# Graph layer and routed feed-forward: order of the last placement, counting of stores, batch sizes and root of the final combination

## The diff under test

Four things. (1) The add of the second bias for one step, which stood before the last tile's `place`, now stands behind it. (2) `STORED_BEHIND` goes from 1 to 0: SyncE, at the end of step s, waits for the store of step s-3, which it issued in that same step, and no longer for that of step s-4. (3) The combination runs in batches of 1, 2, 4 and then six times 7 tiles, where it ran in seven batches of 7. (4) The root takes a first guess refined by one cubic and one quadratic iteration instead of three quadratic ones, and the rows' scaling is interleaved with it.

```diff
-GUESS = 0x5F3759DF - (1 << 22) - (1 << 31)
+E_SIZES = [1, 2, 4, 7, 7, 7, 7, 7, 7]
+GUESS = 0x5F3759DF - (1 << 22)
...
-STORED_BEHIND = 1
+STORED_BEHIND = 0
 SEEN_STORED = MIXED_STEPS - RING - STORED_BEHIND
...
+        gam15 = x_c[0]
...
                 if t >= 2:
                     place(t - 2, counted)
+                if t == TILES + 1:
+                    add_b2(a - 3)
...
-                if b is not None and b >= 2:
+                if b is not None and b >= 2 and t != TILES:
                     add_b2(b - 2)
...
-            def root_of(tiles):
+            def emit(tiles):
                 n, a = len(tiles), tiles[0]
                 h, i, y, u = var_half[:, 0:n], guess_i[:, 0:n], root[:, 0:n], root_a[:, 0:n]
+                rows_left = list(enumerate(tiles))
+
+                def rows_scaled(m):
+                    for j, t in rows_left[0:m]:
+                        v.scalar_tensor_tensor(y_e[t % E_BUFS][0], y_e[t % E_BUFS][0], mv_e[:, j, 0:1], gam15[:, :],
+                                               ALU.subtract, ALU.mult)
+                    del rows_left[0:m]
+                    dve.drain()
+
                 v.scalar_tensor_tensor(h, mv_e[:, 0:n, 1], 0.5, eps_half[:, a:a + n], ALU.mult, ALU.add)
-                dve.drain()
+                rows_scaled(1)
                 v.tensor_scalar(i, h.bitcast(I32), 1, None, ALU.arith_shift_right)
-                dve.drain()
+                rows_scaled(1)
                 v.tensor_scalar(y.bitcast(I32), i, -1.0, float(GUESS), ALU.mult, ALU.add)
-                dve.drain()
-                for _ in range(3):
-                    v.tensor_tensor(u, y, y, ALU.mult)
-                    dve.drain()
-                    v.tensor_tensor(u, u, h, ALU.mult)
-                    dve.drain()
-                    v.scalar_tensor_tensor(y, u, -1.5, y, ALU.add, ALU.mult)
-                    dve.drain()
-
-            def emit(tiles):
-                for j, t in enumerate(tiles):
-                    v.scalar_tensor_tensor(y_e[t % E_BUFS][0], y_e[t % E_BUFS][0], mv_e[:, j, 0:1], gam[:, :],
-                                           ALU.subtract, ALU.mult)
-                root_of(tiles)
+                rows_scaled(1)
+                v.tensor_tensor(u, y, y, ALU.mult)
+                rows_scaled(1)
+                v.tensor_tensor(u, u, h, ALU.mult)
+                rows_scaled(1)
+                v.scalar_tensor_tensor(u, u, -5.0 / 3, u, ALU.add, ALU.mult)
+                rows_scaled(1)
+                v.scalar_tensor_tensor(y, u, 1.25, y, ALU.add, ALU.mult)
+                rows_scaled(n)
+                v.tensor_tensor(u, y, y, ALU.mult)
+                dve.drain()
+                v.scalar_tensor_tensor(u, u, 2.25, h, ALU.mult, ALU.mult)
+                dve.drain()
+                v.scalar_tensor_tensor(y, u, -1.5, y, ALU.add, ALU.mult)
+                dve.drain()
                 for j, t in enumerate(tiles):
                     v.scalar_tensor_tensor(res[t], y_e[t % E_BUFS][0], root[:, j:j + 1], res[t], ALU.mult, ALU.add
                                            ).then_inc(o_ready, 1)
 
-            for a in range(0, TILES, E_TILES):
-                tiles = range(a, min(a + E_TILES, TILES))
+            v.tensor_scalar(gam15[:, :], gam, -1.5, None, ALU.mult)
+            for m, n in enumerate(E_SIZES):
+                tiles = range(sum(E_SIZES[:m]), sum(E_SIZES[:m]) + n)
                 mix(tiles)
                 emit(tiles)
```

More of the change, by code:

```diff
@@ L78 @@
 E_TILES = 7
-GUESS = 0x5F3759DF - (1 << 22) - (1 << 31)
+E_SIZES = [1, 2, 4, 7, 7, 7, 7, 7, 7]
+assert sum(E_SIZES) == TILES
+GUESS = 0x5F3759DF - (1 << 22)
 MIXED_STEPS = 2 * (TILES + 2 - MIX_FROM)
@@ L1325, in mix @@
                 dve.drain()
-            def root_of(tiles):
+            def emit(tiles):
                 n, a = len(tiles), tiles[0]
                 h, i, y, u = var_half[:, 0:n], guess_i[:, 0:n], root[:, 0:n], root_a[:, 0:n]
-                v.scalar_tensor_tensor(h, mv_e[:, 0:n, 1], 0.5, eps_half[:, a:a + n], ALU.mult, ALU.add)
+                rows_left = list(enumerate(tiles))
[5 more added lines that the diff above has]
+                    dve.drain()
+                v.scalar_tensor_tensor(h, mv_e[:, 0:n, 1], 0.5, eps_half[:, a:a + n], ALU.mult, ALU.add)
+                rows_scaled(1)
+                v.tensor_scalar(i, h.bitcast(I32), 1, None, ALU.arith_shift_right)
+                rows_scaled(1)
+                v.tensor_scalar(y.bitcast(I32), i, -1.0, float(GUESS), ALU.mult, ALU.add)
+                rows_scaled(1)
[8 more added lines that the diff above has]
+                v.tensor_tensor(u, y, y, ALU.mult)
@@ L1332, in root_of @@
                 dve.drain()
-                v.tensor_scalar(i, h.bitcast(I32), 1, None, ALU.arith_shift_right)
+                v.scalar_tensor_tensor(u, u, 2.25, h, ALU.mult, ALU.mult)
                 dve.drain()
-                v.tensor_scalar(y.bitcast(I32), i, -1.0, float(GUESS), ALU.mult, ALU.add)
+                v.scalar_tensor_tensor(y, u, -1.5, y, ALU.add, ALU.mult)
                 dve.drain()
-                for _ in range(3):
-                    v.tensor_tensor(u, y, y, ALU.mult)
-                    dve.drain()
-                    v.tensor_tensor(u, u, h, ALU.mult)
-                    dve.drain()
-                    v.scalar_tensor_tensor(y, u, -1.5, y, ALU.add, ALU.mult)
-                    dve.drain()
```

## The program it belongs to

```
x   = x + relu(segment_sum(norm * (LN(x) @ W[type])[src], dst) + LN(x) @ loop + bias)   # 6250 nodes, 106250 edges, width 256
xn  = LN(x)
top = top_k(xn @ gate_w + gate_b, 2);  p = softmax(top)                # 16 experts
moe = sum_k p_k * (relu(xn @ w1[e_k] + b1[e_k]) @ w2[e_k] + b2[e_k])   # 256 -> 512 -> 256
y   = xn + moe
out = x + (y - mean(y)) / sqrt(var(y) + 1e-5) * gamma + beta
```

## The kernel as it stood

| | us |
|---|---|
| median of three runs | 1526.63 |
| profiled execution, device time | 1528.78 |
| its span | 1526.9 |
| PE busy | 1295.0 (85%) |
| DVE busy | 846.8 (55%) |
| POOL busy | 1033.1 (68%) |

### Profiler output for the unedited kernel

One profiled execution on the slowest core, in us unless ns is written; L12 is line 12 of the kernel. 1 busy time (PEld: TensorE's weight loads), 2 busy tenths in 40 slices (PEclk: granted clock), 3 DMA queues, 4 the chain that ended last, 5 costly groups with the idle time before them and its releaser, 6 DMA issues.

```text
span 1526.9 us, 32826 instructions
## 1 busy us (share of the span) xinstructions
PE 1295.0 (85%) x8459; PEld 1176.1 (77%) x8459; DVE 846.8 (55%) x3843; ACT 301.5 (20%) x885; POOL 1033.1 (68%) x1069
## 2 busy tenths in 40 slices
PE   4667878787799989999898999999899997899991
PEld 3456767666688889888888989888888887788880
DVE  6625554555545555556465455555555553407998
ACT  3510000000012211112121211111111111334330
POOL 3267777777777777777777777777777772027771
PEclk9779779687889999999999999999999998999995
DMA  8264443434477777777777777777777774899995
GB/s 346 100 210 116 124 125 106 136 112 125 149 229 232 241 233 251 249 238 233 237 238 235 232 237 248 260 222 246 226 245 239 245 237 121 264 363 393 386 370 192
DMA packets 167535, 343.31 MB, mean 225 GB/s; under 512 B 41129, under 2 KB 103602, under 8 KB 167218
## 3 DMA queue, kind: packets, MB, share of 16 engines
q0 software_dynamic: 49728, 135.86, 29.1%
q10 hardware_dynamic: 50544, 121.06, 23.4%
q1 hardware_dynamic: 67074, 84.23, 15.9%
HBM read 285.05 MB, written 55.55 MB: 223 GB/s over the span
## 4 chain that ended last, share of the span: by engine, by line
PE 32%; POOL 24%; issue 16%; DVE 13%; DMA 7%; DVEq 4%; ACT 1%; POOLq 1%; SPq 1%; ACTq 0%
POOL rows_all L602 20%; PE bank L1443 8%; PE bank L1487 7%; PE bank L1531 6%; PE bank L1545 5%; DMA rows_r<-xn_d,idx_r 3%; POOL disp_d L622 2%; PE bank L1484 2%; DVEq L419 2%; PE bank L1366 2%; DMA disp_d<-yo 1%; POOL rows_r L610 1%; DMA xn_d<-xnT_all 1%; DVE xnT_all L1351 1%; DVE st_e L1321 1%
## 5 line engine op out<-in xcount | busy, mean ns | idle before, releaser
L602 POOL DMA_INDIRECT rows_all<-xn_d,idx_h x784 | 756.9, 965 | 245.1 <-issue 241.1
L1443 PE MATMUL bank<-hot_all,rows_all 128*128 128x128 f32 x3136 | 403.2, 282 | 28.9 <-DMA rows_all<-xn_d,idx_h 28.7
L1443 PEld LDWEIGHTS bank<-hot_all,rows_all 128*128 128x128 f32 x3136 | 376.3, 194 | 41.7 <-DMA rows_all<-xn_d,idx_h 21.3
L1531 PE MATMUL bank<-xdT,w_all 128*128 128x128 f32 x1808 | 231.6, 284 | 0.0
L1531 PEld LDWEIGHTS bank<-xdT,w_all 128*128 128x128 f32 x1808 | 222.7, 201 | 0.1
L1037 DVE SCALAR_TENSOR_TENSOR hot_all<-iota_n,dw_h 128x128 f32<-128x128 f32 x784 | 218.1, 345 | 5.5 <-issue 0.2
L1545 PE MATMUL bank<-w_all,hT_all 128*128 128x256 f32 x904 | 217.8, 384 | 0.0
L1487 PE MATMUL bank<-const_s,zts 128*128 128x256 f32 x784 | 193.0, 403 | 0.0
L1545 PEld LDWEIGHTS bank<-w_all,hT_all 128*128 128x128 f32 x904 | 163.9, 191 | 28.0 <-issue 10.3
L1487 PEld LDWEIGHTS bank<-const_s,zts 128*128 128x128 f32 x784 | 162.5, 207 | 26.6
L774 ACT ACTIVATE hT_all<-bank,w_all 128x128 f32<-128x128 f32 x452 | 129.3, 368 | 185.6 <-PE bank L1531 149.9
(11 more groups left out here) (235 smaller groups left out, 1380.3 us busy)
## 6 DMA issues: line engine op xcount, KB each, us to landing
w_all<-w_in ACTq DMA_DIRECT2D x74, 640.0 KB
w_all<-w_in ACTq DMA_DIRECT2D x74, 514.0 KB
w_all<-w_in SPq DMA_DIRECT2D x39, 514.0 KB
w_all<-w_in SPq DMA_DIRECT2D x31, 512.0 KB
rows_all<-xn_d,idx_h POOLq DMA_INDIRECT x784, 3.5
disp_d<-zeros SPq DMA_DIRECT2D x47, 256.0 KB, 13.3
xd<-disp_d ACTq DMA_DIRECT2D x74, 128.0 KB
disp_d<-yo ACTq DMA_DIRECT2D x71, 128.0 KB
```

The source lines that it names most:

```text
L602: g.indirect_dma_start(out=rows[k], out_offset=None, in_=xn_d, in_offset=bass.IndirectOffsetOnAxis(ap=idx_h[t % IDX_RING][:, k:k + 1], axi ...
L1443: last = mm(windowed(h, at), rows_[:, h * P:(h + 1) * P], hot_.rearrange("p (b n) -> p b n", b=BASES), start=start, stop=stop, skip_group_ ...
L1531: last = mm(h_p[s % 2][:, f * P:(f + 1) * P], w1_s[s % RING][:, k * FF + f * P:k * FF + (f + 1) * P], xdT[s % RING][:, k, :], start=(k == ...
```

## Measured

Change in run time: +4.5%.

The changed kernel took 1598.1 us (median of four, 1592.35 to 1600.41) against 1526.82 us (median of four) for the kernel before: 1.045 times as long, 95% interval 1.043 to 1.047. Its profiled execution has a span of 1590.5 us, 63.6 us more than before.

What follows compares the result with a forecast made beforehand. The tail was taken as bound by SyncE's steps with full DMA engines, then VectorE's combining. With the change, 1309 + 36 x 5.2 = 1496, plus 41, gave 1537 us in span; predicted 1536 us, range 1516 to 1556.

Steps and rivals of the forecast that it cites:

- Gains if SyncE's pace were unchanged: In the tail: start about 6 us earlier, VectorE finished some 7 us earlier, end near 1519 us.
- SyncE stands until its own store has landed: In each tail step: counting in its own turn, SyncE waits for the store just issued and issues no loads.
- The landing of 2.6 to 3.3 us: Result store in SyncE's tail steps: estimated time to land without backlog, with 514 KB of weights ahead of it.
- The forecast step of 5.2 us: SyncE's tail step: landing plus 2.4 us of other issues, 5.0 to 5.7 us, likeliest 5.2.
- From the step to the end: Tail's end: POOL gathers tile 43 at about 1496 us, where it was 1478; 41 us more to the end.

## Looking back

### Why the direction was right and the size wrong

The forecast was 1536 us, within 1516 to 1556, and slower at 0.70. The kernel took 1598.1 us. Its direction and its mechanism held; one term, the landing of the store, was too small, and with it the step and the end.

**The main cause.** At the end of each tail step SyncE waited for a result store which it had issued in that same step, and while it waited it issued no loads. With the constant put back to one step behind and everything else of the change kept, the kernel took 1518.5 us and SyncE's step 4.39 us; with only this constant changed in the kernel before, it took 1601.85 us and the step 6.69 us. The changed kernel's step is 6.52 us. SyncE's waits for stores rose from 24.0 to 104.5 us over 36 steps, and the busy share of the DMA engines between 1400 and 1440 us fell from 1.03 to 0.87.

**Gains if SyncE's pace were unchanged: right.** The forecast for that case was near 1519 us; the run with the constant put back measured 1518.5. That it fits to half a microsecond is in part luck, as the parts were less exact. In that run the tail started 3.8 us earlier than before the change (4.35 in the changed kernel), not 6; a batch of seven got 0.3 us shorter, not 0.6; the first batch started 7.4 us behind the first gather, about as forecast (8); and VectorE's last batch began 9.6 us earlier, where some 7 were forecast. With the constant at 0 the end waits for counted stores, and little of this is left: 1598.1 us with the other three parts, 1601.85 without them.

**SyncE stands until its own store has landed: right.** The chain of waits after shows it, 4.24 us of flight and 1.17 us until the next row load in one of them.

**The landing of 2.6 to 3.3 us: wrong, the step that failed.** The time from a store's issue to the next row load was 5.07 us in the mean; less 1.17 us that leaves a landing of 3.9 us. The forecast step of 5.2 us less the 2.4 us for issues had assumed 2.8. (The issues came out at 2.6, so 1.1 of the 1.3 us that the step was short are the landing's.) The estimate put 514 KB of second weights alone ahead of the store and took a load on idle engines, 2.03 us, as its base. It left out the 128 KB of rows issued ahead of both, the 640 KB instead of 512 KB of second weights before step 82, and the gathers which take part of the rate. The changed kernel's trace has stretches to compare: with 512 KB ahead and GpSimd standing, nine landings were 3.3 us in the mean (2.7 to 3.8), the top of the forecast's range; beside the gathers, 1375 to 1474 us, fourteen were 4.2 (3.6 to 5.3); with 640 KB ahead and GpSimd standing, eight were 4.2. What each of the two costs was not tested by a run of its own.

Shown by runs is that the bytes ahead count: with 256 KB less ahead of the store the step fell from 6.54 to 5.88 us (and the kernel to 1575.1), with 257 KB less behind it the step did not fall (6.68 us against 6.52, kernel 1595.4); each was run once. Moving the store ahead of the second weights within the step hardly shortened the landing (median 4.94 us to the next row load, against 4.99); it let the other issues run during the flight, for a step of 5.43 us and a kernel of 1549.2 us. Its packets show why: 60 of the 128 packets of the first weights, issued in the step before, still went out after the store's issue (median), the last ending 1.7 us after it.

The Trainium skill, page "DMA: Bandwidth & Descriptors", section "Queues, rings and completion order", says that each DMA engine consumes the descriptors of a ring in order. The two runs with halved weights agree: bytes issued ahead of the store cost, bytes issued behind it do not. The section "Anatomy of one DMA — SWDGE (gpsimd) path" has, for transfers issued from GpSimd, a fixed part of about 2.0 us each, mostly the wait for the receipt of the last write, with the bytes at 436 GB/s on top. SyncE's queue is another path, so it is only a comparison: taken over to the 768 KB of rows, second weights and store in a row, it would give an estimate of 3.8 us from the first issue, some 2.4 us from the store's own issue 1.4 us later. This trace has 3.9, and its measurement decides.

**From the step to the end: right in form.** GpSimd's gather of tile 43 was forecast at 1309 + 36 x 5.2 = 1496 us and came at 1545.9, 50 us later: 36 times the 1.32 us by which the step was too small, 47.5 us, and 2.6 us because the tail started at 1311.6 and not at 1309. The rest to the end was forecast at 41 us and took 44.6. Together 53.5 us, the whole gap between the 1537 us forecast for the span and the 1590.5 us measured.

**The range.** It allowed a step of at most about 5.7 us, which puts the end 18 us behind the likeliest case. That did multiply the uncertainty of the landing by 36, but took the uncertainty as half a microsecond; the landing was 1.1 us above the 2.8 assumed, 40 us in the time.

### What to carry to other kernels

A wait in the queue that also issues the prefetches stops the prefetches: before moving it nearer to the transfer it waits for, write the queue's period as issues plus landing and compare it with the period now. Count one turn late in such a queue; letting an engine without loads do the waiting is another way, which no run here tried. Take the landing from the bytes that stand ahead in the same queue, all of them, also those of the turn before, at the rate under load, and multiply its uncertainty by the number of turns.

### What was not expected of the hardware

The same 128 KB store that took 3.9 us in the loop takes far less when nothing stands ahead. At the very end of the changed kernel two such stores were issued 1.87 us apart, and the second was issued only after the first had landed and been counted:

```profile
1563.26 0.35 SPq L547 DMA_DIRECT2D disp_d<-yo  x1
```

```profile
1565.13 0.33 SPq L547 DMA_DIRECT2D disp_d<-yo  x1
```

The trace has the first one's landing at 1.73 us. So a landing is not to be carried from one stage to the next: one was 1.7 us, the others twice that, in the same kernel and from the same queue. And half of the first weights could be left out of the changed kernel's tail, 10 MB in all (39 loads, 257 KB less each), without a change in its time beyond the spread of its runs (1595.4 us, run once). The DMA engines had room there: between 1400 and 1440 us they were busy 0.87 with the whole loads and 0.78 with the halves.
